# Windowed attention on one core: VectorE's two products ahead of its copy, ScalarE's copy between exps and tanhs

### Which function is being tuned?

```python
def _L1_attn_ref(x, Wg, bg, Wv, bv, Wo, bo):
    ...
    dot = jnp.einsum('bhid,bhjd->bhij', g, g)
    nrm = jnp.linalg.norm(g, axis=-1)
    corr = dot / (nrm[..., :, None] * nrm[..., None, :] + 1e-08)
    corr = (corr * m + 1.0) / 2.0                  # m: the window
    denom = jnp.mean(corr, axis=3) + 0.5
    gene_fitness = 1.0 / (denom * jnp.sum(1.0 / denom, axis=2, keepdims=True))
    masked = corr * gene_fitness[..., None] * m + (1.0 - m) * NEG
    attn = jax.nn.softmax(masked, axis=-1)
    ...
    out = jnp.einsum('bhij,bhjd->bhid', attn, v)
    ...
```

### What was edited?

In each turn VectorE makes the two products first and then copies; ScalarE makes the exps first, then copies, then makes the tanhs. No instruction is added or taken away.

```diff
@@ scalar: def iteration(b)
                             for s in range(STEPS):
+                                if present(b, s - EXP_LAG):
+                                    exps(b, s - EXP_LAG)
                                 if present(b, s - COPY_LAG) and copier((s - COPY_LAG) % STEPS) == 0:
                                     copy_probsT(act, 0, b, s - COPY_LAG)
-                                if present(b, s - EXP_LAG):
-                                    exps(b, s - EXP_LAG)
                                 if present(b, s):
                                     tanh(b, s)
@@ vector: def iteration(b)
                             for s in range(STEPS):
+                                if present(b, s - 2):
+                                    corrs(b, s - 2)
                                 if present(b, s - COPY_LAG) and copier((s - COPY_LAG) % STEPS) == 1:
                                     copy_probsT(dve, 1, b, s - COPY_LAG)
-                                if present(b, s - 2):
-                                    corrs(b, s - 2)
```

### What does the profiler show before the change?

How to read it: one execution, slowest core, us unless ns; L and a number is a source line. 1 busy time by engine, 2 the same in 40 slices (tenths; PEclk the granted TensorE clock), 3 DMA queues, 4 the chain that set the end, 5 groups by cost and what they waited for, 6 DMA issues and landing times. The chain is left out here.

```text
span 4996.2 us, 71932 instructions
## 1 busy us (share of the span) xinstructions
PE 4250.4 (85%) x20364; PEld 2565.0 (51%) x20364; DVE 2387.4 (48%) x6374; ACT 1769.0 (35%) x4341; POOL 1205.5 (24%) x2195
## 2 busy tenths in 40 slices
PE   7888888889988878878778777777589999799998
PEld 4555555544444446656544444444333333388877
DVE  4444444445454555555433444444266666343333
ACT  4343333334343321111134444444245555321111
POOL 2222222223232233223234444444200000000000
PEclk9999999999999988989866666666689999799999
DMA  1000000010000000000010000000254343100000
GB/s 59 13 13 13 13 13 13 9 58 16 16 31 16 24 29 13 17 21 13 21 37 14 22 22 22 21 15 23 80 128 120 97 118 90 31 13 25 13 25 13
DMA packets 132762, 168.46 MB, mean 34 GB/s; under 512 B 20852, under 2 KB 95476, under 8 KB 131700
## 3 DMA queue, kind: packets, MB, share of 16 engines
q1 hardware_dynamic: 132600, 166.73, 11.4%
HBM read 114.71 MB, written 51.38 MB: 33 GB/s over the span
## 5 line engine op out<-in xcount | busy, mean ns | idle before, releaser
L344 POOL TENSOR_SCALAR arena<-arena 128x512 f32<-128x512 f32 (+3 forms) x800 | 464.5, 583 | 1320.7 <-DVE arena L456 1256.6
L435 ACT ACTIVATE arena<-bank,arena 128x512 f32<-128x512 f32 (+3 forms) x768 | 439.6, 579 | 284.7 <-DVE arena L452 280.7
L452 DVE TENSOR_REDUCE arena<-bank 128x1 f32<-128x512 f32 (+3 forms) x768 | 416.0, 548 | 227.5 <-PE bank L379 138.3
L388 PE MATMUL bank<-consts,arena 128*128 128x128 f32 x2304 | 389.8, 288 | 134.6 <-DVE arena L425 100.5
L1309 DVE TENSOR_REDUCE arena<-bank 128x1 f32<-128x512 f32 x512 | 339.8, 688 | 205.0 <-PE bank L1082 199.4
L2172 PE MATMUL bank<-arena 16*128 16x256 f32 (+1 forms) x1024 | 242.0, 562 | 199.4 <-DVE weights_odd L2449 197.6
L388 PEld LDWEIGHTS bank<-consts,arena 128*128 128x128 f32 x2304 | 248.7, 142 | 304.4 <-POOL arena L344 164.6
L227 POOL TENSOR_TENSOR small<-small,consts 128x4 f32<-128x4 f32 x48 | 48.8, 1016 | 1446.1 <-DVE small L207 1433.6
L1236 ACT ACTIVATE arena<-bank 128x512 f32<-128x512 f32 x512 | 295.7, 597 | 285.5 <-PE bank L1093 271.6
L375 PE MATMUL bank<-arena 64*128 64x512 f32 (+3 forms) x1536 | 361.1, 537 | 9.5 <-ACT arena L435 7.6
L1498 PE MATMUL bank<-experts_parts 128*128 128x512 f32 x1440 | 350.8, 394 | 14.9 <-DVE experts_parts L1620 14.3
(11 more groups left out here) (259 smaller groups left out, 7619.6 us busy)
## 6 DMA issues: line engine op xcount, KB each, us to landing
tokens_after<-result SPq DMA_DIRECT2D x40, 512.0 KB, 3.2
tokens<-tokens_after SPq DMA_DIRECT2D x40, 512.0 KB, 4.0
residual<-tokens_after SPq DMA_DIRECT2D x40, 512.0 KB, 3.9
l1x_q_rows<-arena_parts SPq DMA_DIRECT2D x24, 512.0 KB, 3.8
l1x_k_rows<-arena_parts SPq DMA_DIRECT2D x24, 512.0 KB, 3.8
arena_parts<-l1x_q_rows SPq DMA_DIRECT2D x64, 192.0 KB, 4.6
arena_parts<-l1x_k_rows SPq DMA_DIRECT2D x64, 192.0 KB, 5.0
arena<-l1a_inverse_rows SPq DMA_DIRECT2D x128, 64.0 KB, 2.0
```

The costliest lines, as they stand in the source:

```text
L344: nc.gpsimd.tensor_scalar(pr, pr, A.rinv[:, u:u + 1], 1.0, ALU.mult, ALU.mult).then_inc(A.probs_ready, 1)
L388: last = nc.tensor.transpose(A.TB[u % 2][:, k * P:(k + 1) * P], A.probs[:, u % P_SLOTS, k * P:(k + 1) * P], A.ident)
L435: nc.scalar.activation(A.probs[:, u % P_SLOTS, 0:nk], A.S[u % PAIR_BANKS][:, 0:nk], ACT.Exp, bias=A.negmax[:, u:u + 1], accum_out=A.sums[: ...
L452: nc.vector.tensor_reduce(A.negmax[:, u:u + 1], A.S[u % PAIR_BANKS][:, 0:nk], AX, ALU.max, negate=True).then_inc(A.negmax_ready, 1)
```

### How long did it take before?

| What | Value |
|---|---|
| median of 3 runs | 5003.8 us |
| profiled execution's own time | 4998.0 us |
| its span | 4996.2 us |
| PE busy | 4250.4 us (85%) |
| DVE busy | 2387.4 us (48%) |
| ACT busy | 1769.0 us (35%) |
| POOL busy | 1205.5 us (24%) |

### What was predicted before the run?

The prediction took stage 3's TensorE-VectorE loop as bound by products waiting behind the copy. Cutting about 168 us of waits at an unchanged clock gave 4836 us; another 40 us for the clock gave about 4795 us, range 4690 to 4865.

### Did it help?

Change in run time: -4.5%.

The changed kernel takes 4777.84 us, median of 4 runs (4768.57 to 4788.49), against 5003.72 us before. The ratio is 0.955, with a 95% interval of 0.9527 to 0.9573: about 226 us less.

What follows compares the result with a forecast made beforehand.

Steps and rivals of the forecast that it cites:

- The term for the waits: Stage 3, TensorE's dots waiting for VectorE's products: 138 waits of 1.42 us shrink to about 0.2 us each, about 168 us saved.
- the remainder: Stage 3: about 0.2 us of each wait stays, since the two products at 0.41 us outlast the transposes a little.
- such side jobs: Stage 3, VectorE's longer jobs outside the products and copy: they still stall some turns; no size given.
- The term for the clock: TensorE in stage 3: granted clock rises somewhat from 0.64 with the gaps gone, matmuls shorten, another 40 us with much room.
- The copy behind the dots: Stage 3: VectorE's copy fits beside the following dots (1.22 us), which outlast it, so the next transposes should hardly wait.
- The feared way to a slower kernel: Stage 3: copies behind exps and products hold up transposes, 216 us against 196.3 us gained, about 5024 us; slower, chance 0.03.

### Why was the prediction right, and which of its terms were off?

**The main cause.** The result is faster, as forecast, because VectorE no longer makes TensorE wait for a copy that the next dots do not need. Before, VectorE idled until TensorE's transposes ended, copied their result for 0.69 us, and only then made two products whose inputs had been ready before the transposes began; the dots of the following step waited 1.46 us in such a turn. In the trace before, 128 of the dots' 140 waits for products in stage 3, 183.4 of 197.6 us, came with products that VectorE began straight after the copy (within 0.15 us); in the trace after, none of the 82 waits that are left did. With VectorE's order changed alone, and ScalarE's left as it was, the kernel takes 4802.79 us against 5005.21 us (ratio 0.9607), and TensorE's wait for products in stage 3 falls from 197.6 us to 56.5 us. The whole change takes 4777.84 us against 5003.72 us (ratio 0.955). The Trainium skill, on its page "TensorE: Matmul & The Clock Gate", section "Architectural detail: the array is 16× 32×32, not 1× 128×128", says that ScalarE's and VectorE's queues are strictly first in, first out. This trace agrees: products whose dots were done stood behind a copy that VectorE had idled 1.00 us to start.

**The term for the waits was too high.** The prediction took 138 waits of 1.42 us and left 0.2 us of each, because the two products outlast the transposes a little: a cut of 168 us. The dots' wait fell by 141.1 us, and all of TensorE's idle time in the stage by 134.4 us. The step that failed is the remainder. 58 of the waits are gone and 82 are left, of 0.69 us each (56.5 / 82), not 0.2 us, and most of them have another cause than the one named. 62 of them, 40.5 us, came with products that VectorE began straight after another of its jobs. The prediction said that such side jobs still stall some turns, and gave them no price. One such turn on the timeline after has 1.38 us of output normalisation ahead of the products, and the dots wait 0.47 us. Turns in which VectorE idled for the dots and then made the products, as the prediction's 0.2 us has it, give only 11 waits, 4.7 us. Five more waits, 9.5 us, come with products that start late after VectorE stood idle. One of them on the timeline after (start, duration, instruction, idle before and its releaser):

```profile
3019.83 0.42 DVE L2449 SCALAR_TENSOR_TENSOR weights_odd<-arena,bank 128x256 f32<-128x256 f32 x1 [3.45 <-issue]
...
3020.65 1.22 PE L2172 MATMUL bank<-arena 16*128 16x256 f32 x4 [1.45 <-DVE weights_odd L2449]
```

VectorE idles 3.45 us here for nothing that the profile shows ("issue"), and the dots wait 1.45 us. There are four such spells ahead of products in the stage, 13.9 us, and a fifth, of 3.19 us, that the profile puts down to ScalarE's exps; before the change five of them, 15.7 us, stood ahead of the copy. All five stand, before and after, at VectorE's first instruction in the second to sixth pass of its loop over sequences. A new order of the turn does not remove them, and what causes them was not tried.

**The term for the clock was too low.** The prediction put 40 us on matmuls made shorter by a higher granted clock. The same 3835 matmul records took 97.7 us less (783.2 to 685.5 us), with the granted clock at 0.72 instead of 0.64. The clock has two levels, 1.2 and 2.4 GHz, so these means are shares of time at each; a group of four dots shows 1.22 us in some turns and 0.70 us in others. The trace bears the whole 97.7 us out as the clock's: of the matmuls' busy time, the part at the lower level fell by 200.9 us (593.0 to 392.1) and the part at the higher rose by about half of that, 103.2 us (190.2 to 293.4), while dots of 256 columns took 0.71 us each at the lower and 0.43 us at the higher level in both kernels. That the clock follows from filled gaps, and not from the order as such, was shown apart: with the old order and three extra matmuls in the gap, the clock rose to 0.69 and the kernel's own matmuls shortened by 34.6 us at least. With one extra matmul it showed 0.65, no clear rise, and no shortening that is clear of how overlaps are counted. Both those kernels were about 0.5% slower, since much of the extra work did not fit into the idle time. The Trainium skill, on its page "TensorE: Matmul & The Clock Gate", section "What's actually happening", says that the throttled state is the default and that activity releases it. The rise from 0.64 to 0.69 by extra matmuls alone agrees.

The two errors partly cancel: 168 + 40 = 208 us were forecast and 134.4 + 97.7 = 232.1 us came off the stage. That the forecast of 4795 us lies within 18 us of the 4777.84 us measured is so in part luck; the 40 us was a guess, put down with much room. The split into idle and busy time is read from the trace and is not two separate gains. A run with the waits gone and the clock held at 0.64 was not tried, so how much of the 97.7 us the waits alone would have returned stays open.

**The copy behind the dots was right.** The prediction held that the copy fits beside the dots. TensorE's transposes wait 7.1 us in the whole stage for VectorE's copies. The feared way to a slower kernel, in which copies behind products and exps hold up the transposes in full for 216 us, did not occur.

**ScalarE's half was underrated, and it depends on the other.** The prediction gave ScalarE's new order (exps, copy, tanhs) no term. Alone it changes nothing that can be told (4999.11 against 5005.21 us, ratio 0.999, interval 0.9974 to 1.0006). On top of VectorE's half it is worth about 0.6% (0.9607 to 0.955, each against its own runs of the kernel before). In one trace of each it cuts the wait of the log-norm matmuls for tanhs from 14.0 to 1.6 us, TensorE's idle time from 89.7 to 77.6 us, and its busy time from 699.6 to 685.5 us. Alone it cut the same wait from 12.3 to 1.9 us and TensorE's idle time from 212.0 to 204.7 us; the dots' wait stayed, and the busy time (783.2 and 784.7 us) did not fall. So what it adds on top of VectorE's half is in good part shorter matmuls; why these come only then stays open.

### What carries over to other kernels?

In a software pipeline, order each engine's turn by what the other engine waits for next: work whose inputs are already there goes ahead of work that must first wait, if the latter's reader comes later. Read it from the timeline: an engine that idles for X, does X's follow-up, and only then releases the engine that made X may have its turn in the wrong order; it has, if the work done last had its inputs earlier. Where the waiting engine is TensorE and its mean granted clock is well under 1, a closed gap can shorten the matmuls as well, here by 97.7 us beside 134.4 us of idle time. A cut of about 10 us in a smaller wait did not show in the time alone, and the same order did once the large wait was gone.

### What did the runs show of the hardware that was not expected?

VectorE's normalisation of the output (L215) met GpSimd's bias add (L183) in the kernel before. The timeline of the kernel before, lines of GpSimd and VectorE:

```profile
2772.07 2.35 POOL L183 TENSOR_TENSOR residual<-residual,weights_odd 128x1024 f32<-128x1024 f32 x1
```

```profile
2772.17 3.63 DVE L215 TENSOR_SCALAR result<-hbuf,small 128x256 f32<-128x256 f32 x4
```

Four such instructions take 3.63 us there, the longest 2.40 us, where the median is 0.49 us; TensorE's dots then waited 2.65 us. The stage has seven such meetings, and in each the instruction that ran beside GpSimd's took 2.3 to 2.4 us. With the new order on VectorE the two no longer meet, and the groups of VectorE's instructions in stage 3 show a mean of 962 ns before and 417 ns after:

```profile
L215 DVE TENSOR_SCALAR result<-hbuf,small 128x256 f32<-128x256 f32 x28 | 25.3, 962 | 0.0
```

```profile
L215 DVE TENSOR_SCALAR result<-hbuf,small 128x256 f32<-128x256 f32 x28 | 9.9, 417 | 0.0
```

This is 15.4 us of VectorE's time that the change returned without touching either line. VectorE's busy time as a whole fell by 12.6 us, as some other short instructions took longer. In the runs with VectorE's old order the long ones remained (mean 964, 948 and 950 ns), and with VectorE's order alone they were gone (408 ns). What makes them slow beside GpSimd was not tried.

A matmul put into an idle gap was not free, either: one extra matmul a turn in the old order took 82.3 us, 23.1 us of it over other matmuls, and displaced only 44.0 us of idle time in a stage that had 212.0 us of it.
